# Soft mixture of experts: slot statistics in a PSUM bank, one logits bank, last rescalings two to a step

## The edit

Three things change. Slot maxima (`neg_slot`) and reciprocal sums (`rsums`) move from SBUF to a PSUM bank, with two places each rather than three; the shift and the scale read them from there as their first operand. The bank comes from the logits, which keep one of two: the logits of each unit now wait for the copy of the unit before. GpSimd's rescalings of the accumulator, one to a step, go two to a step from step 140 on, so that the last is issued in step 146 and no longer in step 152.

```diff
@@ -2250,7 +2250,9 @@
         sb = lambda name, shape: core.sbuf("f0_" + name, shape, ctx=ctx)
         sem = lambda name: core.sem(ctx, "f0_" + name)
         bank = lambda name: core.psum(ctx, f"f0_{name}_bank", [128, 512])
-        logit_banks = [bank("logit0"), bank("logit1")]
+        logit_bank = bank("logit")
+        slot_stats = core.psum(ctx, "f0_slot_stats_bank", [128, 2, 2, CH])
+        neg_slot, rsums = slot_stats[:, 0], slot_stats[:, 1]
         slot_bank, turn_bank = bank("slot"), bank("turn")
         expert_banks, give_banks = [bank("expert0"), bank("expert1")], [bank("give0"), bank("give1")]
         phi_s, = held.tiles
@@ -2259,10 +2261,10 @@
         back, backT = sb("combine", [S, BACKS, G, CH]), sb("combineT", [CH, TURNED, G, S])
         slots, y = sb("slots", [D, KEPT, G, CH]), sb("y", [CH, KEPT, G, D])
         w_s, bias_s = sb("w", [D, 3, EC, D]), sb("bias", [CH, 3, D])
-        slot_max, neg_slot = sb("slot_max", [S, G, CH]), sb("neg_slot_max", [S, 3, CH])
+        slot_max = sb("slot_max", [S, G, CH])
         row_parts, neg_row = sb("neg_row_parts", [S, B]), sb("neg_row_max", [S, 3, B])
         factor = sb("row_factor", [S, 3, B])
-        slot_sum, sums, rsums = sb("slot_sum", [S, G, CH]), sb("sums", [S, CH]), sb("rsums", [S, 3, CH])
+        slot_sum, sums = sb("slot_sum", [S, G, CH]), sb("sums", [S, CH])
         row_part, row_sum = sb("row_part", [S, 3, B]), sb("row_sum", [S, B])
         row_r, row_g = sb("row_r", [S, B]), sb("row_gate", [S, B])
         norm.take_over(None)
@@ -2289,6 +2291,11 @@
                 return m, m // GROUPS, m % GROUPS, m
             return i * LOOP + m, i * 3 + m // GROUPS, m % GROUPS, m
+        def rescales(t):
+
+            reached = lambda t: min(UNITS, max(0, t - RESCALE + 1 + max(0, t - UNITS - GROUPS - 3)))
+            return reached(t - 1), reached(t)
+
         def steps(eng, step):
             def at(i, t):
@@ -2336,8 +2343,8 @@
                             pool.wait_ge(sums_done, c)
                         nc.gpsimd.tensor_tensor(slot_sum[:, :, :], slot_sum[:, :, :] if g > 1 else raw[:, (m - 1) % RING],
                                                 raw[:, m % RING], ALU.add).then_inc(pair_sums, 1)
-                    at = due(RESCALE)
-                    if at:
+                    done, until = rescales(t)
+                    for at in (unit(None, n) for n in range(done, until)):
                         n, c, g, m = at
                         pool.wait_ge(factors, c + 1)
                         if m >= GROUPS:
@@ -2357,7 +2364,7 @@
                 def new_maxima(c, m):
                     k = m // GROUPS % 3
                     dve.wait_ge(slot_seen, c * (GROUPS - 1) + GROUPS - 1)
-                    nc.vector.tensor_reduce(neg_slot[:, k, :], slot_max[:, :, :].rearrange("p b n -> p n b"), AX.X, ALU.max,
+                    nc.vector.tensor_reduce(neg_slot[:, c % 2, :], slot_max[:, :, :].rearrange("p b n -> p n b"), AX.X, ALU.max,
                                             negate=True).then_inc(slot_final, 1)
                     dve.wait_ge(row_seen, c * GROUPS + GROUPS)
                     dve.wait_ge(rows_new, c + 1)
@@ -2381,7 +2388,7 @@
                         dve.wait_ge(cleared, 2)
                     nc.vector.tensor_tensor(row_sum[:, :], row_sum[:, :], factor[:, k, :], ALU.mult).then_inc(rows_scaled, 1)
                     dve.wait_ge(sums_done, c + 1)
-                    nc.vector.reciprocal(rsums[:, k, :], sums[:, :]).then_inc(rsums_done, 1)
+                    nc.vector.reciprocal(rsums[:, c % 2, :], sums[:, :]).then_inc(rsums_done, 1)
                     dve.wait_ge(rows_scaled, c + 1)
                     dve.wait_ge(backs, c * GROUPS + GROUPS)
                     nc.vector.tensor_tensor(row_sum[:, :], row_sum[:, :], row_part[:, k, :], ALU.add).then_inc(rows_added, 1)
@@ -2426,13 +2433,13 @@
                         e = raw[:, m % RING]
                         dve.wait_ge(slot_final, c + 1)
                         dve.wait_ge(backs, n + 1)
-                        nc.vector.tensor_tensor(e, e, wide(neg_slot[:, m // GROUPS % 3, :]), ALU.add).then_inc(shifts, 1)
+                        nc.vector.tensor_tensor(e, wide(neg_slot[:, c % 2, :]), e, ALU.add).then_inc(shifts, 1)
                     at = due(SCALE)
                     if at:
                         n, c, g, m = at
                         e = raw[:, m % RING]
                         dve.wait_ge(rsums_done, c + 1)
-                        nc.vector.tensor_tensor(e, e, wide(rsums[:, m // GROUPS % 3, :]), ALU.mult).then_inc(scaled, 1)
+                        nc.vector.tensor_tensor(e, wide(rsums[:, c % 2, :]), e, ALU.mult).then_inc(scaled, 1)
                     at = due(SEEN)
                     if at:
                         n, c, g, m = at
@@ -2486,7 +2493,7 @@
                         act.wait_ge(logits, n + 1)
                         if m >= RING:
                             act.wait_ge(dispatched, n - RING + 1)
-                        nc.scalar.activation(raw[:, m % RING].rearrange("p b n -> p (b n)"), logit_banks[m % 2][:, :],
+                        nc.scalar.activation(raw[:, m % RING].rearrange("p b n -> p (b n)"), logit_bank[:, :],
                                              ACT.Copy).then_inc(raws, 1)
                     at = due(DISPATCH)
                     if at:
@@ -2595,10 +2602,10 @@
                         n, c, g, m = at
                         if m < GROUPS:
                             pe.wait_ge(norm.xT_ready, g + 1)
-                        if m >= 2:
-                            pe.wait_ge(raws, n - 1)
+                        if n:
+                            pe.wait_ge(raws, n)
                         for j in range(G):
-                            last = nc.tensor.matmul(logit_banks[m % 2][:, j * CH:(j + 1) * CH], norm.xT[:, g, j * S:(j + 1) * S],
+                            last = nc.tensor.matmul(logit_bank[:, j * CH:(j + 1) * CH], norm.xT[:, g, j * S:(j + 1) * S],
                                                     phi_c[:, c, :], start=True, stop=True)
                         last.then_inc(logits, 1)
                 steps(pe, step)
```

## The program it belongs to

```python
logits = jnp.einsum('bmd,dnp->bmnp', x, phi)
dispatch = jax.nn.softmax(logits, axis=0)               # over the batches
combine = jax.nn.softmax(logits.reshape(bsz, m, n * p), axis=-1).reshape(bsz, m, n, p)   # over the slots
slots = jnp.einsum('bmd,bmnp->bnpd', x, dispatch)
y = jnp.einsum('bnpd,nde->bnpe', slots, W) + b[None, :, None, :]
out = jnp.einsum('bnpd,bmnp->bmd', y, combine)
```

## Where the time went without the edit

| | us |
|---|---|
| times of three runs | 2129.06, 2136.81, 2137.63 |
| profiled execution, its own time | 2130.05 |
| its span in the profile | 2128.2 |
| busy: TensorE matmuls / weight loads | 1944.8 / 1485.9 |
| busy: VectorE / ScalarE / GpSimd | 1548.2 / 1228.5 / 815.2 |

### Its profile

How to read it: one execution, slowest core, us unless ns; L and a number is a source line. 1 busy time by engine, 2 the same in 40 slices (tenths; PEclk the granted TensorE clock), 3 DMA queues, 4 the chain that set the end, 5 groups by cost and what they waited for, 6 DMA issues and landing times. The chain is left out here.

```text
span 2128.2 us, 47268 instructions
## 1 busy us (share of the span) xinstructions
PE 1944.8 (91%) x18167; PEld 1485.9 (70%) x18167; DVE 1548.2 (73%) x3176; ACT 1228.5 (58%) x2804; POOL 815.2 (38%) x708
## 2 busy tenths in 40 slices
PE   6779999999996899989999995997998999999986
PEld 3579999999984666656666663675685666666666
DVE  6899999999997888854444436665586666666656
ACT  2498888888861777743233324784522666666642
POOL 4344454545462333334454444441000333332333
PEclk8799999999997999999999998998999999999995
DMA  3000000000002000044553430001000000000001
GB/s 91 20 2 14 9 14 9 14 9 15 15 2 83 9 10 6 2 99 99 117 106 81 81 81 23 8 1 57 1 1 12 1 5 5 5 5 5 1 1 41
DMA packets 41567, 61.67 MB, mean 29 GB/s; under 512 B 9625, under 2 KB 18369, under 8 KB 40961
## 3 DMA queue, kind: packets, MB, share of 16 engines
q1 hardware_dynamic: 41344, 58.66, 11.8%
HBM read 56.03 MB, written 2.62 MB: 28 GB/s over the span
## 5 line engine op out<-in xcount | busy, mean ns | idle before, releaser
L1061 POOL TENSOR_TENSOR a_probs<-a_probs,a_rsums 128x1024 f32<-128x1024 f32 x64 | 121.3, 1896 | 350.3 <-DVE a_rsums L1109 350.3
L1758 POOL TENSOR_TENSOR f_h<-f_gated,f_w_spread 128x512 f32<-128x512 f32 x128 | 161.3, 1266 | 186.7 <-DVE f_gated L1773 100.6
L1773 DVE TENSOR_TENSOR f_gated<-f_silu,f_up 128x512 f32<-128x512 f32 x128 | 87.2, 685 | 178.5 <-PE f_up L1819 171.8
L1801 ACT ACTIVATE f_silu<-f_gate 128x512 f32<-128x512 f32 x128 | 76.3, 597 | 227.5 <-PE f_gate L1819 227.4
L2509 ACT ACTIVATE f_combine<-f_logits,f_neg_row_max 128x128 f32<-128x128 f32 x512 | 198.5, 395 | 1.0 <-DVE f_neg_row_max L2364 1.0
L2337 POOL TENSOR_TENSOR f_slot_sum<-f_slot_sum,f_logits 128x512 f32<-128x512 f32 x96 | 122.7, 1278 | 171.8 <-DVE f_slot_max L2443 137.8
L2345 POOL TENSOR_TENSOR f_acc<-f_acc,f_row_factor 128x512 f32<-128x512 f32 x128 | 136.8, 1070 | 62.2 <-ACT f_logits L2516 40.0
L1834 PEld LDWEIGHTS f_acc<-f_down,f_h 128*128 128x128 f32 x1024 | 129.0, 192 | 39.8 <-issue 34.7
L2574 PE MATMUL f_give_bank<-f_y,f_combineT 128*128 128x128 f32 x1024 | 139.4, 279 | 14.8 <-DVE f_y L2413 9.6
L1097 DVE TENSOR_REDUCE a_negmax<-a_score_bank 128x8 f32<-128x1024 f32 x64 | 78.2, 1221 | 94.3 <-PE a_score_bank L1250 94.2
L2601 PE MATMUL f_logit_bank<-f_phi,f_xT 128*128 128x128 f32 x1024 | 138.0, 279 | 3.2 <-ACT f_logits L2489 3.2
(11 more groups left out here) (336 smaller groups left out, 4895.4 us busy)
## 6 DMA issues: line engine op xcount, KB each, us to landing
f_w_spread<-f_routing_rows SPq DMA_DIRECT2D x64, 512.0 KB, 10.8
f_w<-in_f_w SPq DMA_DIRECT2D x16, 256.0 KB, 2.5
a_cT<-in_ctxT SPq DMA_DIRECT2D x16, 192.0 KB, 2.6
f_gate_up<-in_f_guT SPq DMA_DIRECT2D x1, 2048.0 KB, 7.9
out<-x_resident SPq DMA_DIRECT2D x8, 256.0 KB, 2.4
c_cT<-in_ctxT SPq DMA_DIRECT2D x8, 192.0 KB, 2.7
a_ctx<-in_ctx SPq DMA_DIRECT2D x8, 192.0 KB, 2.5
f_phi<-in_f_phi SPq DMA_DIRECT2D x1, 1024.0 KB, 5.1
```

Source lines behind the costliest of these rows:

```text
L1061: nc.gpsimd.tensor_tensor(probs[:, u], probs[:, u], rsums[:, u, :].unsqueeze(2).to_broadcast([S, 8, S]), ALU.mult).then_inc(normalised, 1)
L1758: nc.gpsimd.tensor_tensor(h[:, u % KEPT, :], gated[:, u % 2, :], w_spread[u // PER][:, u % PER, :], ALU.mult).then_inc(weighted, 1)
```

## A guess before measuring

VectorE was taken to set the steady pace at 4.27 us a unit, TensorE 0.3 us behind. The terms 13 + 3 - 2 = 14 us, from a level between 2130 and 2137, gave about 2120 us, range 2108 to 2135.

## Measured

The edit saved 0.55% of the run time.

The kernel with the change takes 2119.63 us (median of 11 runs, 2118.97 to 2128.19), the kernel before 2131.02 us (median of 11 runs, 2129.06 to 2137.63). The ratio of their times is 0.9945, with a 95% interval from 0.9931 to 0.9959: 9 to 15 us are gone. The profiled execution with the change has a span of 2117.5 us, 10.7 less than the 2128.2 of before.

What follows compares the result with a forecast made beforehand.

Steps and rivals of the forecast that it cites:

- the level that it was taken from: Time of the kernel before, from which the gain was subtracted: between the profiled 2130 us and the median 2137.
- What of the saved VectorE work can be collected: Steady part: 47 us less VectorE work over 128 units, at most 17.6 us collectable before TensorE limits; 13 us taken.
- The unit of 4.27 us: Steady part: VectorE's time for a unit before the change, 158 instructions at about 6.75 a unit; 3.90 us expected after.
- The end: Layer's end: five rescalings in a row stretch a final addition from 1.14 to 4.28 us; spreading them gives 3 us.
- The fill: Filling steps: the single logits bank makes logits wait for each copy, a loss of perhaps 2 us.
- The way to the other side: Single bank: ScalarE late by a 0.6 us copy every third unit, adding 26 us, about 2146 us; slower given 0.12.

## Looking back

### Why the prediction was right, and which terms were not

The forecast of 2120 us met the 2119.63 us measured. That it met it so closely is luck: the gain was 11.4 us for the 14 forecast, the level that it was taken from, about 2134 us, stood 3 us above the 2131.02 measured, and the errors of the single terms, 2 to 7 us each, largely cancelled. In what follows the fill is the time from the layer's first row maximum to the first add into the accumulator, the steady part goes on to the last shift, and the end to the last final addition (gate times accumulator, added to x).

**The main cause.** The shift and the scale read a statistic and the logits, before both from SBUF. Such a shift took 1,012 ns in the mean; with the statistic in PSUM it takes 684 ns, and none of its 128 executions over 693. What stretched it is GpSimd beside it, which also works in SBUF: in the kernel before, the 47 shifts that overlapped no GpSimd instruction took at most 693 ns, the other 81 took 1,180 in the mean; with the change 80 overlap one, and take 685. A shift clear of GpSimd and one beside a rescaling, in the kernel before (L2429 is the shift, L2345 the rescaling), and one beside a rescaling with the change (L2436, L2352):

```profile
434.34 0.68 DVE L2429 TENSOR_TENSOR f_logits<-f_logits,f_neg_slot_max 128x512 f32<-128x512 f32 x1
...
437.60 1.04 POOL L2345 TENSOR_TENSOR f_acc<-f_acc,f_row_factor 128x512 f32<-128x512 f32 x1
437.93 1.25 DVE L2429 TENSOR_TENSOR f_logits<-f_logits,f_neg_slot_max 128x512 f32<-128x512 f32 x1
```

```profile
402.76 1.04 POOL L2352 TENSOR_TENSOR f_acc<-f_acc,f_row_factor 128x512 f32<-128x512 f32 x1
403.11 0.68 DVE L2436 TENSOR_TENSOR f_logits<-f_slot_stats_bank,f_logits 128x512 f32<-128x512 f32 x1
```

VectorE had set the pace of the steady part, which went from 470.9 to 453.1 us, 17.8 us shorter, more than the whole measured gain. With the statistics put back into SBUF and all else of the change kept, the shift took 1,011 ns again, the steady part 470.8 us, and the kernel 2142.63 us, slower than before the change. By the Trainium skill ("SBUF — State Buffer", section "Who interferes with whom") a VectorE instruction with two SBUF inputs contends with a GpSimd instruction that reads SBUF, and one with at most one SBUF input, outside the 2-port modes (which `tensor_tensor` does not have), does not. The trace agrees: beside GpSimd 1,180 ns with two, 685 with one.

**What of the saved VectorE work can be collected.** The prediction said that 47 us of VectorE work go but that TensorE, 0.3 us behind in a unit, becomes the pace, and took 13 us, at most the 17.6 us that the output loads waited for the biased experts. The mechanism was right: those waits fell to 1.6 us, TensorE's matmul records fill 100 us of 100, and halving the scale, another 0.27 us of VectorE work less a unit, left the steady part at 452.8 us, while a quarter of TensorE's turns left out shortened it by 9.7 us. The size was off by 5 us, since nearly the whole wait was collected. The unit of 4.27 us, from the 158 instructions in 100 us, was a little long: by the whole steady part it was 4.20 us (470.9 us over 112 steps), and 4.05 with the change.

**The end.** The prediction took 3 us for one final addition that five rescalings in a row stretch from 1.14 to 4.28 us. It got 5.1. With the rescalings alone put back to one a step, the end took 50.2 us for 45.2, the kernel 2125.3 us, and the stretched addition was there again. What the term lacked is what the stall does to TensorE: in the kernel before, it waited 3.45 us behind that addition, and its next two groups of matmuls took 2.03 and 2.65 us, where the kernel with the change has 1.13 and 1.96, 1.6 us more in all. The granted clock from 657 to 662 us was 0.66 there.

**The fill.** This is the step that failed: "perhaps 2 us" for the single logits bank in the first steps; it cost 8.8 us. The prediction counted a wait of the logits for each copy and did not follow ScalarE's program order: in the first seven steps ScalarE copies the next turned rows ahead of the logits, so a single bank puts the logits, the turning, and both copies in one row, 2.83 us a step for 1.43. With two banks for the first 16 units alone the fill was 59.8 us (69.5 with the change, 60.7 before) and the kernel took 2113.85 us; with the single bank and ScalarE's two copies exchanged it was 64.1 us and the kernel took 2111.94 us. That the second of these is not the slower one, with the longer fill, goes with the rest of the program, 1457.7 us for 1462.1.

**The way to the other side.** The rival was that ScalarE comes late by one copy in every third unit of the steady part, 26 us. It did not happen: the logits' loads waited 0.0 us for that copy from 150 us on. In every step of the steady part the copy ended at least 1.4 us ahead of the next logits' first matmul, as other matmuls lie between two of them.

**The rest of the program**, for which nothing was counted, took 3.6 us more with its code unchanged. It goes with TensorE's clock: in the eight kernels measured here, all with the same code behind the layer, that part is the longer the lower its mean granted clock, in one order without exception, from 1457.1 us at 0.956 to 1466.5 at 0.950; before it was 1458.9 at 0.955, with the change 1462.4 at 0.952. With the change the granted clock fell in places where it had not before: 0.66 from 711 to 716 us, and then at the seam of two layers, where these are the rows (granted clock is the figure before the DMA share):

```profile
core 0: us, PE busy (x) PEld busy (x) DVE busy (x) ACT busy (x) POOL busy (x), PEclk, DMA share, GB/s
907.00:912.00 5.00, 2.96 (x4) 0.59 (x4) 0.22 (x1) 1.01 (x2) 0.45 (x1) 0.80 0.45 103
912.00:917.00 5.00, 3.78 (x16) 3.49 (x16) 0.69 (x1) 0.36 (x1) 0.00 (x0) 0.52 0.99 203
```

In the timeline, the last matmuls of that seam in the kernel before and, below it, with the change:

```profile
922.60 1.13 PE L912 MATMUL a_work_bank<-a_oT,a_w 128*128 128x512 f32 x2 [0.78 <-ACT a_hT L800]
924.51 2.05 PE L920 MATMUL a_work_bank<-a_w,a_hT 128*128 128x128 f32 x16 [0.78 <-ACT a_hT L800]
```

```profile
909.77 1.86 PE L912 MATMUL a_work_bank<-a_oT,a_w 128*128 128x512 f32 x2 [0.78 <-ACT a_hT L800]
912.41 3.78 PE L920 MATMUL a_work_bank<-a_w,a_hT 128*128 128x128 f32 x16 [0.78 <-ACT a_hT L800]
```

Behind the same waits (0.78 us and those ahead of them), the same instructions took 1.86 and 3.78 us in place of 1.13 and 2.05: at the lower of the clock's two levels (1.2 and 2.4 GHz) the two groups cost 2.5 us more. It is not the whole: near 1325 us the kernel with the change wins about 4 us back, where the one before ran at the lower level (granted clock 1.00 from 1323 to 1328 us, 0.50 in the same code before, from 1337 to 1342), and near 1443 us it loses as much again (0.50 from 1441 to 1446 us, 0.98 in the same code before, from 1455 to 1460). That the change as such does this is not shown.

### What to carry to other kernels

Before moving an operand, look at which engine comes next: VectorE was relieved of 0.37 us a unit, and 0.16 us a step were collected (17.8 us over 112 steps) before TensorE was full. A buffer that is free to take from the steady state, because other work lies between its two uses, can still be needed in the fill, where that work isn't there yet; walk through the first steps in each engine's program order, or lend the fill a buffer that is idle until later. Cut a profile into fill, steady part, end and rest before a sum is believed: here the right total came from a level that was 3 us too high and from terms that were off by 7 us (fill), 5 (steady part), 4 (rest) and 2 (end).

### What was not expected of the hardware

Reading the statistic from PSUM costs nothing by itself: shift and scale take 684 and 680 ns with it, and before, from SBUF, the median scale, which GpSimd seldom met (11 of 128), took 680. A train of GpSimd instructions holds each VectorE instruction up for about one of its own, not for the train: of the stretched final addition before the change, which began at 652.02 us and ended at 656.30, each of the four instructions took 1,122 to 1,148 ns, some 345 when alone, and each ended 0.15 us behind one of the five rescalings, the last of which ended at 656.16 us (650.99 and 5.17).

TensorE's clock moves whole microseconds between kernels in code that no edit touched: the two groups of the seam shown above ran at the lower level in four of the eight traces and at the higher in the other four. A difference of 3 us between two executions of this program says nothing by itself; the steady part and the end repeated to 0.1 us where the edit did not touch them (453.09 or 453.10 us, and 45.16 or 45.17).
